# Flamingo block on one core: 256-column warming products at the start only, and key products over 128 columns

**Profiler page.** How to read it: one execution, slowest core, us unless ns; L and a number is a source line. 1 busy time by engine, 2 the same in 40 slices (tenths; PEclk the granted TensorE clock), 3 DMA queues, 4 the chain that set the end, 5 groups by cost and what they waited for, 6 DMA issues and landing times.

```text
span 307.4 us, 6780 instructions
## 1 busy us (share of the span) xinstructions
PE 295.4 (96%) x2119; PEld 274.6 (89%) x2119; DVE 243.2 (79%) x819; ACT 234.3 (76%) x601; POOL 131.1 (43%) x152
## 2 busy tenths in 40 slices
PE   5996999989999999999999999999999999999996
PEld 5975999878999899989998899989998999889886
DVE  2589899999987889779886899878977897567443
ACT  2596787898697967897588959796788958883581
POOL 8376878692246305522334414630542333511300
PEclk9999899999999999999999999999999999999999
DMA  6970000200202002100201010100210000100202
GB/s 204 286 243 2 0 3 0 71 0 2 69 3 68 2 0 70 53 17 2 68 13 55 0 54 15 51 17 0 71 52 17 2 0 11 61 3 0 70 0 68
DMA packets 12281, 13.27 MB, mean 43 GB/s; under 512 B 823, under 2 KB 11696, under 8 KB 12256
## 3 DMA queue, kind: packets, MB, share of 16 engines
q1 hardware_dynamic: 11452, 12.29, 12.6%
q10 hardware_dynamic: 708, 0.46, 0.5%
q0 software_dynamic: 96, 0.21, 0.4%
HBM read 8.76 MB, written 4.19 MB: 42 GB/s over the span
## 4 chain that ended last, share of the span: by engine, by line
PE 85%; DVE 7%; issue 2%; ACT 2%; DMA 1%; POOL 0%; ACTq 0%; DVEq 0%
PE ps_m L1293 22%; PE ps_h L1293 22%; PE ps_m L1526 17%; PE ps_s L1293 9%; PE ps_t L1301 4%; PE ps_t L1471 4%; PE ps_t L1447 2%; DMA gate_row<-in_gates 1%; PE ps_t L1546 1%; PE ps_m L1546 1%; DVE s_neg L1025 1%; PE ps_t L1479 1%; DVE pT_lo L938 1%; ACT hT_hi L699 1%; ACT h_all L699 1%
## 5 line engine op out<-in xcount | busy, mean ns | idle before, releaser
L487 POOL TENSOR_TENSOR prob<-prob,p_inv 128x512 f32<-128x512 f32 x32 | 34.2, 1069 | 66.8 <-DVE p_inv L1041 66.7
L1086 DVE TENSOR_TENSOR hT_lo<-h_all,hT_hi 128x512 fp32r<-128x512 f32 x64 | 42.2, 686 | 18.6 <-ACT hT_hi L699 18.6
L1293 PE MATMUL ps_h<-x1nT_hi,w_tern 128*128 128x512 f32 x128 | 54.4, 425 | 1.2 <-ACT hT_hi L699 0.9
L1526 PE MATMUL ps_m<-w_tern,hT_hi 128*128 128x256 f32 x224 | 55.2, 287 | 0.0
L1526 PE MATMUL ps_m<-w_tern,hT_lo 128*128 128x256 f32 x224 | 53.6, 279 | 0.0
L665 ACT ACTIVATE prob<-s_neg,s_min 128x154 f32<-128x154 f32 x128 | 52.4, 416 | 1.2 <-DVE s_min L1036 1.1
L699 ACT ACTIVATE h_all<-ps_h,b_sb 128x512 f32<-128x512 f32 x64 | 44.6, 697 | 8.2 <-PE ps_h L1293 7.0
L1293 PE MATMUL ps_h<-x1nT_lo,w_tern 128*128 128x512 f32 x128 | 50.6, 395 | 0.0
L463 POOL TENSOR_TENSOR q_cos<-q_cos,q_sin 128x256 f32<-128x256 f32 x32 | 23.6, 738 | 58.4 <-DVE q_sin L992 57.6
L1293 PE MATMUL ps_m<-vw_hi,pT_hi 128*128 128x256 f32 (+1 forms) x160 | 45.5, 284 | 0.0
L1293 PE MATMUL ps_m<-vw_hi,pT_lo 128*128 128x256 f32 (+1 forms) x160 | 44.8, 280 | 0.0
(11 more groups left out here) (162 smaller groups left out, 778.2 us busy)
## 6 DMA issues: line engine op xcount, KB each, us to landing
x_sb<-in_x SPq DMA_DIRECT2D x8, 512.0 KB, 3.5
out_x<-x_both SPq DMA_DIRECT2D x8, 384.0 KB, 2.5
h_all<-in_w1t SPq DMA_DIRECT2D x1, 1024.0 KB, 11.1
w_raw<-in_w2t SPq DMA_DIRECT2D x1, 1024.0 KB, 13.4
out_x<-x_both SPq DMA_DIRECT2D x8, 128.0 KB, 1.7
x_both<-in_ctx_main SPq DMA_DIRECT2D x1, 512.0 KB
wo_raw<-in_wo SPq DMA_DIRECT2D x2, 256.0 KB, 8.4
x_both<-in_wq ACTq DMA_DIRECT2D x1, 256.0 KB, 6.5
```

The lines of the kernel that those rows point to most:

```text
L487: pool.tensor_tensor(main, main, inv.to_broadcast([P, H, P]), ALU.mult)
L1086: dve.tensor_tensor(hT_lo[:, c, :], h_act[c % 4][:], hT_hi[:, c, :], ALU.subtract).then_inc(h_split, 1)
L1293: m = pe.matmul(dst, lhs, rhs, start=(n == 0), stop=(n == len(pairs) - 1))
L1526: m = pe.matmul(dst, a[:, c, P * t:P * (t + 1)], w[:, c, :], start=(c == 0 and a is hT_hi), stop=(c == NF - 1 and a is hT_lo))
```

**Timings so far.**

- time, median of 3 runs: 308.57 us (307.92 to 308.87)
- profiled execution: time / span: 309.19 / 307.4 us
- PE busy, share of the span: 295.4 us, 96%
- VectorE busy: 243.2 us, 79%
- ScalarE busy: 234.3 us, 76%
- PE's share of the chain that ended last: 85%
- PE busy in 4-us stretches from 0 to 32 us: 2.50, 2.11, 4.00, 4.00, 4.00, 2.92, 2.61, 3.36 us

**Reference program.**

```python
def xattn(x, mem, mask, ...):
    xn, mn = _rmsnorm(x, rms_scale), _rmsnorm(mem, rms_scale)
    q = einsum('BTD,NDH->BTNH', xn, q_w)
    k, v = einsum('BSD,cKDH->cBSKH', mn, kv_w)          # 64 columns each
    q, k = _apply_rope(q, q_pos) * HEAD_DIM**-0.5, _apply_rope(k, k_pos)
    probs = softmax(where(mask, q @ k.T, MASK_FILL))
    return einsum('BTNH,NHD->BTD', probs @ v, out_w)
x = x + tanh(g_xattn[0]) * xattn(_layernorm(x), ctx, ...)
h = gelu(_layernorm(x) @ ternary(W1).T + b1)
x = x + tanh(g_ffn[0]) * (h @ ternary(W2).T + b2)
```

**Change tried.** The warming products multiply ones with 256 columns of zeros (prob_tail, which GpSimd clears, so they wait for that) in place of 128 columns of ones. Only the five at the beginning are left; the two ahead of x's first transposes and the four ahead of the keys' transposes are gone. The key products stream 128 columns, those of wk and of wv, in place of the 64 of wk. The 64 value columns of a tile are overwritten by the next tile's products, and nobody reads the last ones.

```diff
-            def keep_warm(n, dst=ps_h[1]):
-
+            def keep_warm(n):
+
+                pe.wait_ge(zeros_set, 1)
+                zeros = prob_tail[:].rearrange("p t h s -> p (t h s)")[:, 0:D]
                 for _ in range(n):
-                    pe.matmul(dst[:, 0:P], ones_sb[:], ones_sb[:], start=True, stop=True)
+                    pe.matmul(ps_h[1][:, 0:D], ones_sb[:], zeros, start=True, stop=True)
...
                 for t in range(CT):
-                    m = products(ps_h[1][:, C * t:C * (t + 1)],
-                                 [(ctx_T[k][:, P * t:P * (t + 1)] if t < B else ctx_T_tail[k], wkv[:, 0, k, :])
+                    m = products(ps_h[1][:, C * t:C * (t + 2)],
+                                 [(ctx_T[k][:, P * t:P * (t + 1)] if t < B else ctx_T_tail[k], wkv[:, :, k, :])
                                   for k in range(KD)])
...
                 context_T(1)
-                keep_warm(2)
                 x_T(BEFORE, 0)
                 k_products()
                 x_T(BEFORE, 1)
                 sum_wq()
                 v_products(0)
-                keep_warm(4, ps_s[1])
                 k_T()
```

**Outcome.** The kernel needs nearly the same time, 0.34% less.

Over 20 executions each the median went from 308.76 us to 307.65 us; the ratio of after to before is 0.9966, 95% interval [0.9951, 0.9981]. So the change gains about 0.34%, or 1.05 us (0.0034 x 308.76). The executions of the changed kernel spread more widely than the median tells: 305.90 to 309.09 us, with the mean granted clock at 1.0 in six of them, 0.993 to 0.994 in ten and 0.988 to 0.989 in four. The profiled one took 308.34 us (span 306.5), against 309.19 us (span 307.4) before.

A forecast was written before the change was run, and what follows sets the result against it. TensorE's chain of waits bounds the fill, VectorE from 20 us. Gains of 0.85, 0.4, 0.85 and 0.5 make 2.6 us, less 0.25 and about 0.8: some 1.5 us earlier, about -1.3 passed on: 307.3 us, range 305.3 to 309.4.

The forecast's parts named there:

- the other two parts, counted as gains: In the fill: the warming that goes was to give 0.85 us, the key products at full rate 0.5 us.
- Full rate some 4 us earlier: Start of the fill: TensorE at full rate before the context's transposes end; these give back 0.85 us, x's first 0.4.
- the rotated keys and the sum of wq 1.5 us earlier: In the fill: both come some 1.5 us earlier; from 20 us VectorE passes most on, about -1.3 us.
- ScalarE's copies of the context and the arrival of x: In the fill: these don't get faster and take back about 0.8 us of the gain.
- a gain of 0.5: Key products in the fill: 20 x 0.11 = 2.2 us at full rate, giving 0.5 us.
- The named risk: Without later warmings TensorE waits between 9 and 19 us and falls to half rate: 310.3 us; chance of slower 0.18.

**Why the prediction was right, and where its steps failed.**

The forecast was 307.3 us, 1.3 us faster: wider warming at the start, without a gap to the first real work, brings TensorE's full rate forward, and the shorter fill shows at the end. Measured was 307.65 us and a ratio of 0.9966 [0.9951, 0.9981], 1.05 us faster. The direction and the size hold; that the size came out so close is partly luck, as the early warming alone gave about twice as much and the other two parts, counted as gains, did not add to it. The main cause of the gain is the one named, the early 256-column warming: put into the kernel before alone it gave 306.74 us against 309.16 us, ratio 0.9937 [0.9916, 0.9957], and with the old warming put back into the changed kernel no execution was below 307.48 us, where the changed kernel had seven of 20 below 307.2 us. The new warming differs from the old in three ways, its width, its zeros in place of ones, and that it reaches the next work without the gap of 2.1 us; no run separates them.

- **"Full rate some 4 us earlier" holds in a share of the executions, not in each.** That is the step that failed, since the sum of the forecast treated it as certain. In the profiled execution of the changed kernel, x's first transposes took 0.85 us for four, as before, and the key products' pace rose only at 14 us. In the profiles of all four other kernels that have the new warming, the context's eight transposes took 1.12 us instead of 1.92 and x's four 0.60 to 0.66 instead of 1.06, so the rate was full by 8 us (these are times of the timeline, which runs to the end of a group's last product; the chain of waits has 1.71 and 0.85 us for the 1.92 and 1.06). The times of the changed kernel agree: of its six executions with a mean granted clock of 1.0 five took 305.90 to 306.39 us and the profiled one 308.34 us. The trace cannot show this in the granted clock, which reads 1.00 from the start in all of them; the instruction durations show it. The Trainium skill, in "TensorE: Matmul & The Clock Gate", section "What's actually happening", says that the gate starts throttled, that activity releases it, and that it watches activity on a schedule of its own that a kernel's start does not reset. A rise that came by 8 us in some executions and at 14 us in another, with the same warming from 1.8 us to between 6.1 and 6.4 us, fits that, but no run here shows the schedule itself. The Trainium skill's section gives the spread of the rise as 500 ns either way; here the rises lie some 6 us apart, and the measurement decides.

- **The fill passed the early rate on.** The forecast had the rotated keys and the sum of wq 1.5 us earlier. With the initial warming alone changed, VectorE's first rotation of queries, its work on the first query products, started at 17.95 us against 19.97 us before, 2.0 us earlier. In the other three profiled kernels whose rate rose early it started at 17.88, 18.34 and 19.66 us; in the last of these ScalarE waited 2.0 us for the transfer of wo, which it rounds ahead of wq. Not all of such a gain need be the rate: without the later warmings, and with the old start, the rotation came at 18.54 us. ScalarE's copies of the context and the arrival of x were put at 0.8 us taken back, without a row behind it; in these four profiles TensorE idled 0.25 to 0.70 us ahead of the key products. From the rotation to the end of the fill (the first score product of the third tile) it took 13.0 us in the four profiled executions where TensorE kept 2.4 GHz in between and 14.3 to 14.6 us in the four where it fell to 1.2 GHz for a while, and from there to the end of the kernel 272.8 to 273.2 us in all eight. So what the fill gives up does show at the end.

- **The key products were mis-sized.** They were put at 2.2 us over 128 columns, a gain of 0.5 that went by the price of a warming product. With 128 columns they took 2.47 us at full rate and 3.70 us in the profiled execution, against 2.71 us before. At 64 columns and full rate they took 2.42 us, so half the columns save almost nothing there: something other than the streamed columns sets their pace, and what it is was not looked into.

- **Taking the later warmings out was no clear gain.** The first of them was counted at 0.85 us. Done alone, taking both out gave a ratio of 0.9998 [0.9966, 1.0029], with a median 1.07 us shorter and three of twelve executions at 310.5 to 311.6 us. With the warmings put back, the changed kernel took 307.16 us, no more than without them. The long executions, which no profile shows, keep this undecided.

- **The named risk came true in part.** It was that without the later warmings TensorE's rate falls again, at 310.3 us. The mean granted clock was 0.988 to 0.989 in four of 20 executions of the changed kernel (308.2 to 309.1 us), twice the loss that one half-clock stretch of the kernel before made; with 64-column keys it was 0.989 or less in six of twelve, and with the whole change and six warming products more in a wait at 27 us in one of twelve. With the early warming and the later ones both there, none of 18 executions was below 0.993; with neither there, none of 23, leaving out the one that took 478.0 us at 0.566. By these counts it takes both the new early warming and the lack of the later ones. With 64-column keys and no later warmings, the early warming made no clear difference: the ratio to the kernel before was 0.9978 [0.9947, 1.0010] with it and 0.9998 [0.9966, 1.0029] without. No profiled execution had two stretches, so where the second lies is not shown.

So by the ratios the whole change gains about half of what its first part gives alone (0.34% against 0.63%, the latter from six executions; the intervals overlap a little). The counts of low clocks point to the missing later warmings as what gives the rest back, but it is not settled: the intervals of the changed kernel with the later warmings put back, 0.9940 to 1.0002, and with 64-column keys, 0.9947 to 1.0010, are too wide.

One reading would have gone wrong: the two profiles alone. There the changed kernel was 0.4 us behind at 20 us, and the gain was a half-clock stretch from 30 to 34 us that was missing. But by their mean clock such stretches were nearly as many after as before: the kernel before had one in 50 of 52 executions; of the 20 of the changed one, six had none, ten had one and four had two, if a mean of 0.989 stands for two. Among the executions with a mean clock of 0.993 to 0.994 alone, the median was 307.65 us after (ten) and 308.89 us before (50). So the stretch is not what the medians differ by.

**What to carry to other kernels.**

Try warming TensorE where it would be idle anyway, before the first data land, with enough work to reach the first real products; here that was worth 0.63% alone, though it is not shown that the missing gap is what counts. Judge such a change by many executions and by each part alone, since a single profile shows one draw of when the rate rises and falls. Look at durations of equal instructions, not at the granted clock alone, to see at which rate the start of a kernel runs.

**What the runs showed of the hardware.**

The clock that the profile grants reads 1.00 in stretches that run at half rate: after the change the same four transposes took 0.85 us at 10.7 us and 0.44 us at 15.3 us, both under 1.00. A fall in the middle of the kernel does show, as 0.50.

Where the rate is full early, another limit shows, and in two of the four profiles it is a transfer. In the changed kernel with the later warmings back, the chain of waits up to 15 us is no longer TensorE's but that of wo, which ScalarE rounds ahead of wq (start us, us, what):

```profile
6.14 8.53 DMA wo_raw<-in_wo
...
14.69 0.80 ACT hT_lo L618
...
15.66 0.62 ACT wq_hi L600
```

With 64-column keys it is wo as well, landing at 15.85 us. In the other two the chain still begins with the warming, and goes over ScalarE's copies of the context before the key products; with the initial warming alone changed:

```profile
9.49 0.59 ACT prob L571
...
10.22 2.42 PE ps_h L1293 x20
```
